# Wide layer's keys and values computed during infini and cross and kept in DRAM; geo's weights composed once

## The diff under test

- Keys and values of the wide layer (which depend on ctx and weights alone) are made in 16 steps `keys_values`, spread over infini and cross, with one unsplit fp32 matmul where there were three split ones. ScalarE copies them to a staging buffer (the memory of the later PQ tiles), and SyncE stores them to a DRAM tensor `kept`, 512 KB a group.
- In the wide layer a step `fetch` loads a group's keys and values from DRAM in one of four buffers KV. Only the queries are still made there, from split parts, in one "a" job.
- Only w_q is split on GpSimd (4 pieces); w_k and w_v are loaded whole ahead of the tables of the later layers.
- Geo's two weight products are composed once into 128x128 matrices, and each chunk multiplies by those alone.
- All hand-set times are new.

```diff
@@ WHEN
-        "project": -0.852, ... (WIDE)
+        "keys_values": -2.018, "keys_values_later": 1.994, ... (INFINI)
+        "compose": -12.479, ... (GEO)
+        "fetch": 0.232, "project": 0.3, "maxima0": 1.597, ... "values": 4.016, ... (WIDE)
@@ schedule
+            for g in range(NG):
+                steps.append((when["keys_values"] + (NG * u + g) * when["keys_values_later"], "keys_values", c, g))
@@ buffers
-        whole = sb("whole", [P, 2, SW // PIECES])
+        whole = sb("whole", [P, PIECES, SW // PIECES])
+        wk_wv = sb("wk_wv", [P, 2, H * HD])
-        QK = [[sb(f"qk{i}_{p}", [P, 2, S]) for p in range(2)] for i in range(2)]
-        VW = [sb(f"vw{i}", [P, QT, GROUP, HD]) for i in range(3)]
+        Q = [sb(f"q{i}", [P, 2, S]) for i in range(2)]
+        KV = [sb(f"kv{i}", [P, 2, 2 * S]) for i in range(4)]
+        staged = [PQ[n // 2][:].rearrange("p j t k -> p (j t k)")[:, n % 2 * 4 * S:(n % 2 + 1) * 4 * S].rearrange(
+            "p (a s) -> p a s", a=2) for n in range(4)]
@@ SyncE
+            for k in range(2):
+                sp.dma_start(wk_wv[:, k, :], ctx_weights[:, k * H * HD:(k + 1) * H * HD]).then_inc(wk_wv_loaded, 16)
             for i in range(INFINI + 1, LAYERS):
                 sp.dma_start(table[i][:], tables[i]).then_inc(table_loaded[i], 16)
...
+            for what, c, g in STEPS:
+                if what == "keys_values":
+                    n = keep_number(c, g)
+                    sp.wait_ge(psa_taken, a_after["keys_values", c, g])
+                    sp.dma_start(kept[n, :, :], staged[n % 4].rearrange("p a s -> p (a s)")).then_inc(kept_stored[n % 4], 16)
+                if what == "fetch":
+                    n = keep_number(c, g)
+                    if n == 0:
+                        for stored_slot in kept_stored:
+                            sp.wait_ge(stored_slot, 16 * NG * B // 4)
+                    if n >= 4:
+                        sp.wait_ge(psa_ready, a_after["values", c - 1, g])
+                    sp.dma_start(KV[n % 4][:].rearrange("p a s -> p (a s)"), kept[n, :, :]).then_inc(kv_fetched[n % 4], 16)
@@ TensorE, geo
-                if layer == GEO:
-                    o = a_slot(seen)
-                    mm(o[:, 0:S], W(GEO, "q3"), xnT[u][:])
-                    mm(o[:, S:2 * S], W(GEO, "k3"), xnT[u][:]).then_inc(psa_ready, 1)
...
+            def compose(seen):
+                pe.wait_ge(table_loaded[GEO], 16)
+                o = a_slot(seen)
+                for k, name in enumerate(("q", "k")):
+                    last = mm(o[:, k * D:(k + 1) * D], W(GEO, name + "3")[0:3 * H, :], W(GEO, name)[0:3 * H, :])
+                last.then_inc(psa_ready, 1)
@@ TensorE, new step
+            def keys_values(seen, u, c, g):
+                pe.wait_ge(psa_taken, a_after["enter", u, 0])
+                if c == 0 and g == 0:
+                    pe.wait_ge(wk_wv_loaded, 32)
+                o = a_slot(seen)
+                for p in range(2):
+                    w = (2 * g + p) * P
+                    last = mm(o[:, p * S:(p + 1) * S], wk_wv[:, 0, w:w + P], ctxT[u][:])
+                last.then_inc(psa_ready, 1)
+                o = a_slot(seen)
+                for t in range(QT):
+                    last = mm(o[:, t * S:(t + 1) * S], ctxT[u][:, t * P:(t + 1) * P], wk_wv[:, 1, g * S:(g + 1) * S])
+                last.then_inc(psa_ready, 1)
@@ TensorE, project of the wide layer
-                    for t in range(QT):
-                        last = thrice(o[:, t * S:(t + 1) * S], [part[:, t * P:(t + 1) * P] for part in ctx_parts],
-                                      halves("v", g * S, S))
+                    for p in range(2):
+                        last = thrice(o[:, p * S:(p + 1) * S], halves((2 * g + p) * P, P), x_parts)
                     last.then_inc(psa_ready, 1)
-                    for p in range(2):
-                        w = (2 * g + p) * P
-                        o = v_slot(seen) if p else a_slot(seen)
-                        thrice(o[:, 0:S], halves("q", w, P), x_parts)
-                        thrice(o[:, S:2 * S], halves("k", w, P), ctx_parts).then_inc(psv_ready if p else psa_ready, 1)
@@ TensorE, scores and values of the wide layer
+                    pe.wait_ge(kv_fetched[n % 4], 16 * (n // 4 + 1))
+                    q, k = Q[i % 2][:, t, :], KV[n % 4][:, 0, t * S:(t + 1) * S]
...
+                    v = KV[keep_number(c, g) % 4][:, 1, :].rearrange("p (t j d) -> p t j d", t=QT, j=GROUP)
@@ ScalarE
+            def keys_values(seen, c, g):
+                n = keep_number(c, g)
+                if n >= 4:
+                    act.wait_ge(kept_stored[n % 4], 16 * (n // 4))
+                for a in range(2):
+                    o = a_job(seen)
+                    act.activation(staged[n % 4][:, a, :], o[:], ACT.Copy).then_inc(psa_taken, 1)
...
-                    for t in range(QT):
-                        last = act.activation(VW[i % 3][:, t, :, 0:HD], o[:, t * S:(t + 1) * S].rearrange("p (h d) -> p h d", d=HD),
-                                              ACT.Copy)
-                    last.then_inc(psa_taken, 1)
-                    o = a_job(seen)
-                    act.activation(QK[i % 2][0][:].rearrange("p k s -> p (k s)"), o[:], ACT.Copy).then_inc(psa_taken, 1)
+                    act.activation(Q[i % 2][:].rearrange("p k s -> p (k s)"), o[:], ACT.Copy).then_inc(psa_taken, 1)
@@ VectorE, project of the wide layer
-                if layer == WIDE:
-                    o = v_job(seen)
-                    dve.tensor_copy(QK[i % 2][1][:].rearrange("p k s -> p (k s)"), o[:]).then_inc(psv_taken, 1)
```

More of the change, by code:

```diff
@@ L49 @@
 }
-SPLIT = [("q", H * HD), ("k", H * HD), ("v", H * HD)]
-PIECES = 12
+PIECES = 4
 CONSTANTS = [("ident", 128), ("blocks", D + H), ("iota", 8), ("strip_one", 1)]
@@ L86 @@
     INFINI: {
[L87 to L90, removed]
+        "keys_values": -2.018, "keys_values_later": 1.994, "enter": -6.535, "ones": -59.307, "enter_scale": -6.09,
@@ L91 @@
+        "enter_columns": -4.98, "constants": -5.278, "prepare": -4.659, "parts": -4.386, "recall": -3.21,
+        "project": -3.875, "remember": -2.496, "answer": -2.21, "maxima0": -3.408, "maxima1": -2.661,
+        "turn_max": -2.281, "exps1": -1.485, "exps0": -1.419, "values": -0.193, "normalise": 0.383, "merge": 4.136,
+        "output": 5.115, "scale": 5.899, "to_columns": 6.919,
     },
     CROSS: {
-        "prepare": -0.108, "parts": -3.891, "project": -3.351, "maxima1": -2.656, "maxima0": -2.028,
@@ L94 @@
-        "turn_max": -1.645, "exps1": -0.994, "exps0": -0.655, "values": 0.194, "normalise": 0.845, "merge": 4.683,
-        "output": 5.032, "scale": 6.16, "to_columns": 6.794,
+        "prepare": -2.563, "parts": -4.368, "project": -3.74, "maxima1": -3.301, "maxima0": -2.451,
+        "turn_max": -2.038, "exps1": -1.411, "exps0": -1.213, "values": -0.309, "normalise": 0.288, "merge": 3.9,
+        "output": 5.672, "scale": 6.036, "to_columns": 6.758,
     },
     MOE: {
-        "prepare": 7.017, "turn_gates": 7.966, "block0": 8.468, "block1": 8.718, "block2": 9.074, "block3": 9.639,
@@ L99 @@
-        "block4": 9.92, "block5": 10.553, "output": 11.067, "scale": 12.034, "to_columns": 12.528,
+        "prepare": 7.431, "turn_gates": 8.146, "block0": 8.636, "block1": 8.991, "block2": 9.551, "block3": 9.785,
+        "block4": 10.216, "block5": 10.457, "output": 12.372, "scale": 12.974, "to_columns": 13.593,
     },
     GEO: {
-        "prepare": -3.194, "parts": -2.955, "project": -2.341, "maxima0": -1.819, "maxima1": -1.079,
-        "turn_max": -0.572, "exps1": -0.018, "exps0": 0.13, "values": 1.327, "normalise": 1.714, "merge": 5.034,
@@ L104 @@
-        "output": 6.115, "scale": 6.794, "to_columns": 7.262,
+        "compose": -12.479, "prepare": 0.415, "parts": -1.866, "project": -0.99, "maxima0": -0.379, "maxima1": 0.124,
+        "turn_max": 0.746, "exps1": 1.52, "exps0": 1.733, "values": 2.648, "normalise": 3.009, "merge": 6.979,
+        "output": 7.861, "scale": 8.277, "to_columns": 9.335,
     },
     WIDE: {
-        "prepare": -30.898, "parts": -1.322, "project": -0.852, "maxima0": -0.479, "maxima1": -0.075, "exps0": -0.27,
-        "exps1": 0.261, "shares0": 0.438, "shares1": 0.789, "turns0": 0.95, "turns1": 1.487, "values": 1.946,
@@ L109 @@
-        "output": 5.297, "output_part": 4.404, "output_later": 0.215, "scale": 6.077, "to_columns": 6.402,
+        "fetch": 0.232, "prepare": -44.13, "parts": -0.358, "project": 0.3, "maxima0": 1.597, "maxima1": 1.989,
+        "exps0": 1.701, "exps1": 2.277, "shares0": 2.341, "shares1": 2.634, "turns0": 3.095, "turns1": 3.566,
+        "values": 4.016, "output": 7.264, "output_part": 6.507, "output_later": 0.099, "scale": 7.775,
+        "to_columns": 8.491,
     },
     FFN: {
-        "channel": 9.309, "output": 15.702,
+        "channel": 11.567, "output": 19.407,
@@ L156, in schedule @@
             step("prepare")
+        if c == GEO * B:
+            step("compose")
```

(92 more changed lines are left out.)

16 lines of the change are left out of this document (3 added, 13 removed).

## What the kernel has to compute

```python
# wide (L1_xattn): 16 heads of 64; xn is the layernorm of x [4, 256, 128], ctx is ctx_1024 [4, 256, 128], an input
Q = xn  @ w_q      # w_q, w_k, w_v: [128, 1024]
K = ctx @ w_k
V = ctx @ w_v
out = concat_heads(softmax(Q_h K_h^T / sqrt(64)) V_h) @ w_o

# geo (L1_attn): 16 heads of 3 components; wq, wk: [128, 48]
q3, k3 = xn @ wq, xn @ wk
# scores of a head from q3_h, k3_h (3 components) and, per head, one direction head_dirs[h]:
# the table's q and k, [48, 128], take 3 components to the 8 columns of each head; values and output as usual
```

## Baseline

| what | us |
|---|---|
| device time, median of 3 runs | 466.09 (464.43 to 469.11) |
| the profiled execution, its own time | 464.65 |
| its span in the profile | 462.9 |
| TensorE matmul busy | 420.9 (91%) |
| VectorE busy | 349.5 (75%) |
| ScalarE busy | 279.5 (60%) |
| GpSimd busy | 167.6 (36%) |
| copy of a wide value tile, 128x256, ScalarE (L951), 32 of them | 0.383 each |
| copy of queries and keys, 128x512, ScalarE (L955), 16 | 0.599 each |
| copy of queries and keys, 128x512, VectorE (L1222), 16 | 0.691 each |

### Profiler output for the unedited kernel

One profiled execution on the slowest core, in us unless ns is written; L12 is line 12 of the kernel. 1 busy time (PEld: TensorE's weight loads), 2 busy tenths in 40 slices (PEclk: granted clock), 3 DMA queues, 4 the chain that ended last, 5 costly groups with the idle time before them and its releaser, 6 DMA issues.

```text
span 462.9 us, 11340 instructions
## 1 busy us (share of the span) xinstructions
PE 420.9 (91%) x4168; PEld 322.3 (70%) x4168; DVE 349.5 (75%) x1176; ACT 279.5 (60%) x762; POOL 167.6 (36%) x316
## 2 busy tenths in 40 slices
PE   4798979899998889999899999899999999999996
PEld 3565757566665557777677776677788778779775
DVE  5546787689998999988998889677856754764643
ACT  3244555455787746654556577686775775865732
POOL 3025474457113011103441344435434444353530
PEclk9667999799999999998999999999999999999999
DMA  7400000000000000000000000000000000000001
GB/s 250 190 0 1 4 14 1 13 3 13 1 13 13 2 13 0 13 13 13 14 0 2 1 1 2 2 1 2 1 1 1 1 1 1 2 2 0 1 13 34
DMA packets 6341, 7.62 MB, mean 16 GB/s; under 512 B 528, under 2 KB 5520, under 8 KB 6160
## 3 DMA queue, kind: packets, MB, share of 16 engines
q1 hardware_dynamic: 6288, 6.91, 4.6%
HBM read 6.38 MB, written 0.52 MB: 15 GB/s over the span
## 4 chain that ended last, share of the span: by engine, by line
PE 63%; DVE 27%; ACT 6%; issue 3%; POOL 0%; POOLq 0%; DVEq 0%; ACTq 0%
PE ps L508 52%; PE ps L511 11%; DVE max_strips L1261 6%; DVE ps L1257 3%; DVE qk L1222 2%; DVE stats L1140 1%; DVE hidden_a L1229 1%; DVE xn L1151 1%; ACT pt L987 1%; DVE qk_low L1180 1%; DVE strips L1268 1%; DVE x L1326 1%; ACT pq L975 1%; DVE mixed L1281 1%; DVE combine L1214 1%
## 5 line engine op out<-in xcount | busy, mean ns | idle before, releaser
L508 PE MATMUL ps<-strips 32*64 32x64 f32 (+2 forms) x1152 | 68.7, 286 | 17.2 <-ACT pt L987 6.4
L1047 POOL TENSOR_TENSOR pq<-pq,wide_shares 128x1024 f32<-128x1024 f32 x32 | 60.5, 1893 | 58.4 <-DVE wide_shares L1292 58.4
L508 PEld LDWEIGHTS ps<-strips 32*128 32x128 f32 (+1 forms) x1152 | 49.0, 172 | 41.9 <-issue 14.5
L975 ACT ACTIVATE pq<-ps,wide_max 128x256 f32<-128x256 f32 x128 | 58.8, 475 | 25.8 <-DVE wide_max L1245 25.8
L1261 DVE TENSOR_REDUCE max_strips<-ps 128x2 f32<-128x128 f32 (+1 forms) x128 | 56.6, 485 | 15.6 <-PE ps L508 15.3
L987 ACT ACTIVATE pt<-ps 128x256 f32<-128x256 f32 (+1 forms) x128 | 53.9, 492 | 19.4 <-PE ps L508 17.9
L1084 POOL TENSOR_SCALAR var_eps<-meanvar 128x2 f32<-128x2 f32 x24 | 5.3, 222 | 133.4 <-DVE meanvar L1143 133.4
L1297 DVE COPY pt<-ps 128x512 f32<-128x512 f32 x48 | 32.3, 682 | 19.9 <-PE ps L511 18.9
L1245 DVE TENSOR_REDUCE wide_max<-ps 128x2 f32<-128x512 f32 x64 | 40.8, 681 | 7.5 <-PE ps L508 7.5
L946 ACT ACTIVATE strips<-ps,consts 128x512 fp32r<-128x512 f32 x48 | 33.0, 688 | 20.2 <-PE ps L508 19.4
L1257 DVE CUSTOM_DVE_ANT_0 ps<-ps,masks 128x128 f32<-128x128 f32 (+1 forms) x128 | 41.6, 388 | 1.2 <-PE ps L508 1.1
(11 more groups left out here) (162 smaller groups left out, 950.8 us busy)
## 6 DMA issues: line engine op xcount, KB each, us to landing
whole<-in_to_split SPq DMA_DIRECT2D x12, 128.0 KB, 2.2
table<-in_table SPq DMA_DIRECT2D x1, 1412.0 KB, 8.1
x<-in_x SPq DMA_DIRECT2D x4, 128.0 KB, 3.6
table<-in_table SPq DMA_DIRECT2D x1, 512.0 KB, 9.3
out<-x SPq DMA_DIRECT2D x4, 128.0 KB, 1.8
table<-in_table SPq DMA_DIRECT2D x1, 384.0 KB, 8.5
table<-in_table SPq DMA_DIRECT2D x1, 321.5 KB, 5.2
table<-in_table SPq DMA_DIRECT2D x1, 264.0 KB, 3.2
```

The source lines that it names most:

```text
L508: return pe.matmul(o, l, r, start=start, stop=stop)
L975: last = act.activation(PQ[i % 2][:, j, tile, :], s_bank(n)[:, tile * S:(tile + 1) * S], ACT.Exp, bias=wide_max[i % 2][:, tile, j:j + 1], ...
L1047: pool.tensor_tensor(e, e, share[:, :, None].to_broadcast([P, 2 * QT, S]), ALU.mult).then_inc(shared, 1)
```

## A guess before measuring

The prediction took TensorE to bound the wide stage, with no engine full where work is added. From 466.1 us it took 20 (wide stage) and 1 (geo) and added 10 (early work): 455 us, range 445 to 465.

## Measured

Change in run time: -4.3%.

The changed kernel takes 447.63 us (median of 10 runs, 446.27 to 448.56) against 466.99 us of the kernel before (10 runs beside it): a ratio of 0.957 with a 95% interval of 0.954 to 0.960, so 19.4 us less. The forecast was 455 us with a range of 445 to 465. Executions that took over 1.5% longer than the fastest of their kernel are left out of every ratio and interval here; the medians are of all executions.

The account below looks back on a forecast made before the run.

Parts of the forecast that it names:

- 20 us gained in the wide stage: Wide stage: 16 groups each lose 12 split matmuls, 23 us of TensorE in all, of which 20 us is taken as gained.
- the bound of the wide stage: From 360 to 400 us TensorE bounds the kernel, busy 39.18 of 40 us, and stays the limit after the change.
- The price of a plain fp32 matmul: Unsplit matmuls of 256 columns: four read as taking 0.87 us, so 0.22 us each.
- Two plain for six split at 0.44 against 0.72 us: Keys and values: two plain fp32 matmuls replace six split ones, at 0.44 against 0.72 us.
- I count 10 of the 14 us as paid: Infini and cross: early matmuls add 14 us of TensorE, part hidden in its gaps; 10 us lengthens the kernel.
- 1.4 us a group: Wide stage: each of 16 groups loses 12 split matmuls at 0.12 us, 1.4 us of TensorE.
- ScalarE's copies: Infini and cross: 32 added copies of 0.6 us, 19 us of ScalarE, spread through both.
- The fetches: Wide stage: 0.5 MB a group into four buffers, 2 us each at 250 GB/s, with no wait expected.
- Banks held in series: Infini and cross: added jobs hold two PSUM banks, 2.1 us each, 34 us in all, 479 us; slower by over 1%: 0.08.
- Geo's saving: Geo loses eight matmuls, 1.8 us, and four ScalarE copies of 0.6 us; 1 us counted, as VectorE leads there.

## Afterwards

### Why the prediction landed near, and where its steps failed

The forecast was faster, 455 us, by 20 us gained in the wide stage, 1 in geo and 10 paid in infini and cross. 447.6 us came. The direction held, and the bound of the wide stage was read rightly. Two other steps failed, and a third term, the new times, was never priced. That the number landed near is in part luck: the added work was priced at half (14 for 28 us), and the share of it taken as paid, 10 of 14, was too high. With both errors in it, 9 us net (10 less geo's 1) stood for the 6.2 us that the wide stage began later. At the right price and the same share it would have been 20 us for the added work, and the forecast 465 us.

**The main cause.** Two things make the gain. The wide stage is 24.2 us shorter (137.3 to 113.1), as 192 split matmuls are gone from the engine that bounds it: TensorE is busy there 110.4 us for 134.2. And the work that comes in their place delays the start of that stage by 6.2 us only, in the new program order. With the old order put back into the changed kernel, the stage began 23.2 us later than before, was 15.8 us shorter, and the kernel took 468.4 us, 3 to 4 more than the kernel before.

TensorE's total work hardly changed. At full clock the change removes 192 split matmuls at 0.12 us (23 us) and, at the same price as the others, eight of geo's at 0.44 us (3.5 us), and adds 64 plain ones at 0.44 us (28 us): about 2 us more in all. What shrank is TensorE's idle time, from 42.0 to 31.7 us (10 us, all of it ahead of the wide stage: 33.1 to 22.9), and its time at half clock. The stretches ahead of the wide layer, before and then after:

```profile
0.00:60.00 60.00, 46.81 (x496) 33.60 (x496) 36.41 (x135) 25.52 (x62) 18.92 (x60) 0.80 0.25 86
60.00:110.00 50.00, 45.58 (x686) 33.26 (x686) 40.34 (x162) 25.43 (x67) 29.65 (x86) 0.93 0.03 7
110.00:216.00 106.00, 96.87 (x961) 69.89 (x958) 98.68 (x310) 70.32 (x154) 22.24 (x51) 0.99 0.04 10
```

```profile
0.00:60.00 60.00, 49.91 (x567) 37.54 (x568) 37.62 (x142) 31.31 (x74) 21.57 (x68) 0.91 0.38 134
110.00:216.00 106.00, 101.47 (x942) 75.20 (x936) 91.33 (x268) 73.63 (x155) 14.28 (x33) 0.98 0.16 61
```

A mean of 0.80 over 60 us is 24 us at half clock. Summed so, before has 24 + 7 + 2 = 33 us at half clock and after 11 + 0 + 4 = 15: 18 us less, worth up to 9 us of full-clock work. Idle 10, clock 9, work -2: 17 us, against 17.7 measured in the spans. This accounts for two executions and does not show that the clock gave 9 us. The kernel before took 463.0 and 463.2 us in executions with a mean clock of 0.988 (11 us at half clock), 464.7 to 465.1 in those with 0.962 or 0.963 (35 us), and 466.3 to 467.0 in those with 0.977: 24 us less at half clock went with 2 us less time, and time and clock don't fall into one order.

Work was carried from a stage where TensorE was idle 3.1 of 137.3 us into stages where it was idle more, and in the new program order that idle time shrinks. It takes both: the changed kernel in the old order took 468.4 us, the old work in the new order of the first four sublayers (wide and ffn moved later together) 489.6, and the kernel before 465 to 467.

**The price of a plain fp32 matmul** was the first failure. The prediction read "x4 ... 0.87 us" as four matmuls of 256 columns at 0.22 us. It was two: each plain fp32 matmul is two records (64 of them added to the kernel before raise its records from 4168 to 4296), and costs 0.43 to 0.44 us, as a kernel with plain matmuls in place of the split ones showed (469.5 us, its wide stage 4.8 us longer). "Two plain for six split at 0.44 against 0.72 us" was really 0.87 against 0.70 us, and the added work 28 us, not 14. The Trainium skill ("FP8 and Floating Point Precision", TensorE Precision Notes) says that true FP32 takes four passes through the array; the trace agrees in size, 0.43 us for a plain one against 0.12 us for one fp32r matmul of as many columns.

**"I count 10 of the 14 us as paid"** was the second. What is paid hangs on the program order. With the matmuls and copies added to the kernel before, in its old order, they cost 24 us (489.0 us), all of it ahead of the wide layer. In the new order no cost shows: with the early matmuls and copies left out, the changed kernel took 449.4 to 460.2 us in four runs, not less than 447.6. At the start of the last of the four merges of cross, the added work moves the old order from 216.8 to 240.3 us, and the new order from 220.4 (in an execution of 458.1 us) to 211.2.

**Why more work need not take more time.** With the early matmuls out, TensorE stood idle 2.00 us ahead of 61.9 and 89.1 us, the granted clock fell to 0.50 behind each, and the mean from 60 to 110 us was 0.71. The kernel before in the new order, which lacks these matmuls too, shows the same two waits and the same 0.71. With the matmuls in and nearly no copies, that stretch had 49.92 of 50 us busy at clock 1.00, and the kernel took 447.1 us. So the matmuls fill time in which TensorE otherwise waits and then runs at half clock. The clock falls behind waits here, and not behind load. The Trainium skill ("TensorE: Matmul & The Clock Gate", "HAM oscillation") describes a kernel whose waits between bursts of matmuls throttle the clock over and over, and the trace agrees in kind. What stays open is the share of the clock by itself. No run held it fixed, and without the matmuls one execution took 449.4 and another 458.1 us at the same mean clock over the span (0.950 and 0.951), so something besides the clock differs between those two.

**The hand-set times** were given no price at all, though the diff changes every one. They are about 21 us of the result: with the old times put back the changed kernel took 468.4 us, for 447.6. Of that, 8.4 us lie in the wide stage (121.5 to 113.1 us, 5.0 of them less idle time of TensorE), and the rest ahead of it; how much each layer's times bring there was not tried.

**What held.** The wide stage is bound by TensorE and loses its twelve split matmuls a group. 1.4 us a group was expected, and in the old order TensorE's busy time fell by just that (20.4 us over 15 groups); but its idle time rose from 3.1 to 7.7 us, so the stage got 15.8 us shorter. With the new times it got 24.2 us shorter, against the 20 counted. ScalarE's copies are off the path: cut to one column each, they left the kernel at 447.1 us for 447.6. The fetches hold nobody up: no wait on the fetched tile ends with a DMA, and 512 KB lands in 3.3 us against 2 estimated. "Banks held in series", 34 us paid and 479 us in all, did not come; even in the old order the added work cost 24 us and not 34. Geo's saving was not measured by itself.

### What to carry to other kernels

Before pricing a matmul from the trace, count records against the program: an fp32 matmul may be two. Take its price from a whole group or from two kernels, as part of it can show up as a longer first step of the next matmul. Ask what a change does to the gaps of the bounding engine: here, moving work out of a full stage paid only once the program order was set anew for it. When a diff also changes the order, run the change in the old order and the old work in the new one, since here neither half shows the result.

### What the hardware showed that was not expected

Three fp32r matmuls (high-high, high-low, low-high) of 256 columns take 0.35 us, one plain fp32 matmul 0.43 us: the split form is the faster one, apart from the work of splitting. And a kernel need not gain time by doing less: a wait of 2.00 us was followed by 7 and then 20 us of half clock on a busy TensorE, while with 28 us more matmuls in infini and cross the kernel took 446.3 to 448.6 us, against 449.4 to 460.2 without them.
